# Gathered slots of a recommendation tower: ranked by first use, written in place, spread over five runs

## The edit

- The slots are ranked by where the field is first used as a side (formerly by field number). The sides are listed as first and then second members of the "and" pairs, then the "or" pair.
- Each slot is gathered straight into its place in `iv` and transposed there, in place; the rows of `iv` now stand in another order within a partition, and views (`by_block`) reorder them where they are read.
- The 28 quarter gathers start in five runs, each behind an event: slots 0 and 1 once the "not" rows are transposed, 2 and 3, 4, 5, and 6 each later.
- A side waits for as many slots as its place in the ranking can need (2, 4, 5 or 6), not for all seven.
- The chunks of the pairs' first half come in `PAIR_ORDER`; the chunks with the "and" sides of low rank are ahead.
- Weight chunks 1, 2 and 3 are held until one, three and four "not" gathers have been issued; formerly chunk 2 was held for four issued and chunk 3 for the last one landed.
- The indexing of the sides moves behind chunk 3 on VectorE, the sums of the remaining rows move to other chunks, and there is one warm-up matmul fewer.

```diff
-WARM = 5
+WARM = 4
...
+ROWS_FIRST = {1: 1, 2: 3, 3: 4}
+PAIR_ORDER = [(0, kk, n) for kk, n in [(0, 0), (0, 1), (1, 0), (1, 1), (0, 2), (1, 2), (2, 0), (2, 1),
+                                       (2, 2), (3, 2), (3, 0), (0, 3), (3, 1), (1, 3), (2, 3), (3, 3)]]
+PAIR_ORDER += [(1, kk, n) for kk in range(KC) for n in range(4)]
+def pair_acc(half, n):
+    return 3 * half + (0 if n < 2 else 2)
...
-        return C_PAIR + half * 4 * KC + 4 * (KC - 1) + (1 if which < 2 else 3)
+        return C_PAIR + max(i for i, (h, kk, n) in enumerate(PAIR_ORDER) if h == half and (n < 2) == (which < 2))
...
-SIDES_AT = {15: [(0, 0), (2, 0), (1, 0), (3, 0)], 16: [(4, 0), (5, 0)],
-            19: [(0, 1), (2, 1)], 20: [(1, 1), (3, 1)], 21: [(4, 1), (5, 1)]}
+SIDES_AT = {15: [(0, 0), (2, 0), (1, 0), (3, 0)], 18: [(4, 0)],
+            19: [(0, 1), (2, 1)], 20: [(1, 1), (3, 1)], 21: [(4, 1)], 23: [(5, 0)], 28: [(5, 1)]}
+SIDE_LIST = (0, 2, 1, 3, 4, 5)
+SLOTS_BY_SIDE = {0: 2, 2: 2, 1: 4, 3: 4, 4: 5, 5: 6}
...
-REST_AT = {19 + 3 * slot: slot for slot in range(ALL_SLOTS)}
+REST_AT = {10: 0, 11: 1, 16: 2, 17: 3, 22: 4, 28: SLOTS, 40: SLOTS + 1, 41: 5, 44: 6}
+REST_NO = {slot: n for n, slot in enumerate(REST_AT.values())}
+INDEX_SIDES_AT = 3
...
-SLOT_AT = {4: 0, 5: 1, 7: 2, 9: 3, 11: 4, 12: 5, 13: 6}
+SLOT_AT = {7: 0, 8: 1, 12: 2, 14: 3, 18: 4, 23: 5, 26: 6}
...
-LOADS_AT = {18: "top", 24: "a1"}
+LOADS_AT = {8: "top", 24: "a1"}
...
-                eng.wait_ge(slot_turned, SLOTS)
+                eng.wait_ge(slot_turned, SLOTS_BY_SIDE[i])
...
-            chunk(1)
-            sp.dma_start(bias_sb[:], bias).then_inc(bias_in, 16)
-            for c in range(2, CHUNKS):
-                if c == 2:
-                    sp.wait_ge(not_gathers, 2 * NOTS)
-                elif c == 3:
-                    sp.wait_ge(not_gathered[NOTS - 1][1], 16)
+            for c in range(1, CHUNKS):
+                if c in ROWS_FIRST:
+                    sp.wait_ge(not_gathers, ROWS_FIRST[c])
                 chunk(c)
+                if c == 3:
+                    sp.dma_start(bias_sb[:], bias).then_inc(bias_in, 16)
...
             for slot in range(SLOTS):
-                n = NOTS + slot
-                if n >= GATHER_RING:
-                    m = n - GATHER_RING
-                    if m < NOTS:
-                        pool.wait_ge(turned, TURN_NO["not", m, 1] + 1)
-                    else:
-                        pool.wait_ge(slot_turned, m - NOTS + 1)
+                if slot == 0:
+                    pool.wait_ge(turned, TURN_NO["not", NOTS - 1, 1] + 1)
+                elif slot == 2:
+                    pool.wait_ge(x_lo, SPLIT_NO["hid", NOTS - 1, 1] + 1)
+                elif slot == 4:
+                    pool.wait_ge(tanh_written, NOTS)
+                elif slot == 5:
+                    pool.wait_ge(biased, BIASED_NO["tanh", NOTS - 1, 1] + 1)
+                elif slot == 6:
+                    pool.wait_ge(x_lo, SPLIT_NO["side", 5, 0] + 1)
                 for g in range(GROUPS):
                     nc.gpsimd.indirect_dma_start(
-                        gather_rows[:, n % GATHER_RING, g * QUARTER:(g + 1) * QUARTER], None, quarters,
+                        iv[:, slot, g * QUARTER:(g + 1) * QUARTER], None, quarters,
                         bass.IndirectOffsetOnAxis(quarter_idx[:, g, slot:slot + 1], 0), engine_sem=slot_gathers
-                    ).then_inc(gathered[n % GATHER_RING], 16)
+                    ).then_inc(gathered[slot], 16)
...
+            opened = set()
+            for i, (half, kk, n) in enumerate(PAIR_ORDER):
+                c, a, side = C_PAIR + i, A_PAIR + pair_acc(half, n), n % 2
+                first, last = a not in opened, c == acc_last_chunk(a)
+                opened.add(a)
+                if n < 2:
+                    chunk(c, [(("side", 2 * pair + side), kk, a + pair, first, last) for pair in range(2)])
+                else:
+                    chunk(c, [(("side", 4 + side), kk, a, first, last)])
...
+            step(V.tensor_tensor(side_pick, onehot[:, NOTS:F, :], over(first_weight, 2, [P, SIDES, F]), ALU.mult))
+            step(V.tensor_reduce(first_use[:], side_pick.rearrange("p s f -> p f s"), AX.X, ALU.min))
+            step(V.scalar_tensor_tensor(out=first_use[:], in0=first_use[:], scalar=float(2 * F), in1=iota,
+                                        op0=ALU.mult, op1=ALU.add))
+            step(V.tensor_tensor(before, over(first_use[:], 1, [P, F, F]), over(first_use[:], 2, [P, F, F]), ALU.is_lt))
+            step(V.tensor_tensor(before, before, over(other[:], 1, [P, F, F]), ALU.mult))
...
+            V.tensor_reduce(unused[:, 0:1], in_slot[:, SLOTS - 1, :], AX.X, ALU.add)
             step(V.tensor_reduce(quarter_idx_f[:], quarter_of, AX.X, ALU.add))
             V.tensor_copy(quarter_idx[:, :, 0:SLOTS - 1], quarter_idx_f[:, :, 0:SLOTS - 1])
-            V.tensor_tensor(quarter_idx[:, :, SLOTS - 1], quarter_idx_f[:, :, SLOTS - 1],
-                            quarter_idx_f[:, :, SLOTS - 2], ALU.max).then_inc(slots_ready, 1)
+            step(V.tensor_scalar(unused[:, 1:2], unused[:, 0:1], -1.0, 1.0, ALU.mult, ALU.add))
+            V.scalar_tensor_tensor(out=quarter_idx[:, :, SLOTS - 1], in0=quarter_idx_f[:, :, SLOTS - 2],
+                                   scalar=unused[:, 1:2], in1=quarter_idx_f[:, :, SLOTS - 1],
+                                   op0=ALU.mult, op1=ALU.add).then_inc(slots_ready, 1)
...
+                dve.wait_ge(gathered[slot], 16 * GROUPS)
+                V.transpose(iv[:, slot, :], iv[:, slot, :]).then_inc(slot_turned, 1)
...
-            index_sides()
...
+                if c == INDEX_SIDES_AT:
+                    index_sides()
```

More of the change, by code:

```diff
@@ L103 @@
     2: [("not", 1, 1)],
-    5: [("hid", 0, 0), ("hid", 1, 0)],
+    6: [("hid", 0, 0), ("hid", 1, 0)],
     9: [("hid", 0, 1), ("hid", 1, 1)],
     13: [("tanh", 0, 0), ("tanh", 1, 0)],
-    18: [("tanh", 0, 1), ("tanh", 1, 1)],
-    33: [("and", 0, 0)],
-    34: [("or", 0, 0)],
+    19: [("tanh", 0, 1), ("tanh", 1, 1)],
+    36: [("and", 0, 0)],
+    37: [("or", 0, 0)],
     52: [("and", 0, 1)],
@@ L161 @@
 EVAC_NO = {step: n for n, step in enumerate(EVAC)}
-EVAC_AT = {30: (8, 9), 46: (11, 12)}
+EVAC_AT = {32: (8, 9), 46: (11, 12)}
 COPIES_AT = {4: [("hid", 0, 0), ("hid", 1, 0)], 8: [("hid", 0, 1), ("hid", 1, 1)],
@@ L174 @@
             ("z", 0, 0): A_Z, ("z", 0, 1): A_Z + 1, ("z", 0, 2): A_Z + 1, ("top", 0, 0): A_T1, ("top", 0, 1): A_T1}
-RELU_AND_AT = {30: 0, 46: 1}
-SUM_AND_AT = {31: 0, 47: 1}
+RELU_AND_AT = {32: 0, 46: 1}
+SUM_AND_AT = {33: 0, 47: 1}
 ROW_TURNS = [t for t in TURNS if t[0] != "not"]
@@ L204 @@
 GROUPS = ROWS // LANE
-GATHER_RING = 3
-SLOT_AT = {4: 0, 5: 1, 7: 2, 9: 3, 11: 4, 12: 5, 13: 6}
+SLOT_AT = {7: 0, 8: 1, 12: 2, 14: 3, 18: 4, 23: 5, 26: 6}
 I_IDS, I_FIELDS, I_BASE, I_IOTA, I_GROUP = (F * i for i in range(5))
 I_QBASE = I_GROUP + GROUPS * F
-I_BEFORE = I_QBASE + F
-I_SLOT = I_BEFORE + F * F
+I_FIRST = I_QBASE + F
+I_SLOT = I_FIRST + SIDES
 NSMALL = I_SLOT + ALL_SLOTS
-LOADS_AT = {18: "top", 24: "a1"}
+LOADS_AT = {8: "top", 24: "a1"}
 def build_tower(nc, table, small, weights, bias, bias_a1, z_bias, w_dense, dense, b_top2, w_top3, identity, out):
@@ L230, in build_tower @@
         iv_flat = iv[:].rearrange("p f n -> p (f n)")
-        gather_rows = sb("gather_rows", [P, GATHER_RING, H])
-        rest = gather_rows[:, 0, :]
-        z_sum = gather_rows[:, 1, :]
+        not_rows = sb("not_rows", [P, NOTS, H])
+        rest = not_rows[:, 0, :]
+        z_sum = not_rows[:, 1, :]
         row_buf = sb("row_buf", [P, ROW_RING, HALF])
@@ L248, in build_tower @@
         other = sb("other", [P, F])
+        first_use = sb("first_use", [P, F])
         rank = sb("rank", [P, F])
+        unused = sb("unused", [P, 2])
         in_slot = sb("in_slot", [P, ALL_SLOTS, F])
@@ L287, in build_tower @@
         not_gathered = [[sem(f"not_gathered{i}{h}") for h in range(2)] for i in range(NOTS)]
-        gathered = [sem(f"gathered{i}") for i in range(GATHER_RING)]
+        gathered = [sem(f"gathered{slot}") for slot in range(SLOTS)]
         turned = sem("turned")
@@ L320, in x_part, with by_block @@
             first, n = span(split)
-            return x_hl[:, X_OF[split[:2]], part, first:first + n]
+            part = x_hl[:, X_OF[split[:2]], part, first:first + n]
+            return part.rearrange("p (k g l) -> p k g l", g=GROUPS, l=LANE) if split[0] == "side" else part
+        def by_block(rows):
+            return rows.rearrange("p (g k l) -> p k g l", g=GROUPS, l=LANE)
         def wait_acc_read(eng, a):
@@ L357, in split_source @@
             if kind == "side":
-                return iv_flat[:, bass.ds(bases[i] * H + half * HALF, HALF)]
+                return by_block(iv_flat[:, bass.ds(bases[SIDE_LIST.index(i)] * H, H)])[:, half * HT:(half + 1) * HT]
             first, n = span(split)
@@ L408, in _ @@
                 for i in range(NOTS):
```

(60 more changed lines are left out.)

## The computation

```python
e = stack([tbl_f[ids[:, f]] for f in range(8)], axis=1)      # (1024, 8, 1024)
t = tanh(relu(e[:, not_idx] @ Wn1 + bn1) @ Wn2 + bn2)        # not_idx = [2, 3]
iv = e.at[:, not_idx].set(t)
def pair_fuse(pairs, W1, b1, W2, b2):                        # W1: (2048, 1024)
    v = concatenate([iv[:, pairs[:, 0]], iv[:, pairs[:, 1]]], axis=-1)
    return relu(v @ W1 + b1) @ W2 + b2
and_out = pair_fuse([[0, 1], [2, 3]], ...)
or_out = pair_fuse([[4, 5]], ...)
z = (and_out.sum(1) + or_out.sum(1) + iv[:, 6] + iv[:, 7]) / 5
h = relu(concatenate([z, dense_ctx], 1) @ W_top1 + b_top1)   # 1040 -> 512
y = relu(h @ W_top2 + b_top2) @ W_top3                       # 512 -> 256 -> 1
```

## Where the time went without the edit

| | before |
|---|---|
| median of 3 runs (lowest to highest) | 182.69 us (181.25 to 190.53) |
| profiled execution, its own time | 182.35 us |
| its span, slowest core (5) | 180.5 us |
| spans of the 8 cores | 175.1 to 180.5 us |
| TensorE matmul busy | 161.5 us (89%) |
| VectorE busy | 134.8 us (75%) |
| ScalarE busy | 96.4 us (53%) |
| GpSimd busy | 35.3 us (20%) |
| DMA, mean rate of the core | 232 GB/s |

### Profiler output for the unedited kernel

One profiled execution on the slowest core, in us unless ns is written; L12 is line 12 of the kernel. 1 busy time (PEld: TensorE's weight loads), 2 busy tenths in 40 slices (PEclk: granted clock), 3 DMA queues, 4 the chain that ended last, 5 costly groups with the idle time before them and its releaser, 6 DMA issues.

```text
span 180.5 us, 2139 instructions; the slowest of 8 cores (175.1 to 180.5 us)
## 1 busy us (share of the span) xinstructions
PE 161.5 (89%) x704; PEld 127.6 (71%) x704; DVE 134.8 (75%) x174; ACT 96.4 (53%) x124; POOL 35.3 (20%) x36
## 2 busy tenths in 40 slices
PE   6769749997079999999999999999999999979993
PEld 2258438885067888888888887888888888857662
DVE  4655476993049966996999998899967797978702
ACT  3253435370047239967974439285372975958420
POOL 1887850688407300000000000000000000000000
PEclk9999987999657999999999999999999999999999
DMA  4977999999806893999446997757998679994000
GB/s 56 306 193 217 304 331 307 342 321 240 327 1 154 198 280 114 263 259 373 153 155 222 318 346 292 226 200 242 304 334 296 217 215 372 291 336 180 0 0 4
DMA packets 12515, 41.90 MB, mean 232 GB/s; under 512 B 1972, under 2 KB 2375, under 8 KB 12504
## 3 DMA queue, kind: packets, MB, share of 16 engines
q1 hardware_dynamic: 10840, 37.04, 63.8%
q0 software_dynamic: 1664, 4.72, 9.9%
HBM read 41.75 MB, written 0.00 MB: 231 GB/s over the span
## 4 chain that ended last, share of the span: by engine, by line
PE 55%; DMA 13%; DVE 8%; issue 8%; another core or an unknown queue 6%; ACT 5%; POOL 2%; SPq 2%; ACTq 1%; DVEq 0%
PE psum L475 49%; DMA w_raw<-in_weights 11%; DVE w_hl L726 5%; PE psum L451 4%; ACT w_hl L573 3%; POOL gather_rows L409 2%; SPq L374 2%; DMA small_i<-in_small 1%; DMA gather_rows<-in_table,idx 1%; PE psum L544 1%; ACT row_buf L599 1%; DVE row_buf L790 1%; DVE iv L797 1%; DVE turned_sum L780 1%
## 5 line engine op out<-in xcount | busy, mean ns | idle before, releaser
L475 PE MATMUL psum<-w_hl,x_hl 128*128 128x512 f32 x600 | 144.1, 399 | 4.0 <-issue 3.6
L475 PEld LDWEIGHTS psum<-w_hl,x_hl 128*128 128x128 f32 x600 | 113.9, 192 | 28.9 <-issue 5.3
L726 DVE TENSOR_TENSOR w_hl<-w_raw,w_hl 128x1024 fp32r<-128x1024 f32 x69 | 81.9, 1222 | 25.8 <-ACT w_hl L573 25.1
L573 ACT ACTIVATE w_hl<-w_raw 128x1024 fp32r<-128x1024 f32 x69 | 70.5, 1052 | 27.5 <-DMA w_raw<-in_weights 15.4
L425 POOL DMA_INDIRECT gather_rows<-in_table,quarter_idx x28 | 30.2, 1080 | 20.7 <-DVE iv L797 13.7
L599 ACT ACTIVATE row_buf<-psum 128x512 f32<-128x512 f32 (+1 forms) x15 | 7.3, 529 | 18.0 <-remote 10.7
L451 PE MATMUL psum<-ident,row_buf 128*128 128x128 f32 x60 | 9.6, 297 | 8.2 <-ACT row_buf L599 7.9
L451 PEld LDWEIGHTS psum<-ident,row_buf 128*128 128x128 f32 x60 | 7.5, 151 | 11.5 <-ACT row_buf L599 9.9
L743 DVE TENSOR_TENSOR x_hl<-psum,x_hl 128x256 fp32r<-128x256 f32 (+1 forms) x10 | 5.0, 528 | 11.1 <-ACT x_hl L587 6.7
L812 DVE SCALAR_TENSOR_TENSOR gather_rows<-iv,remain_slot,gather_rows 128x1024 f32<-128x1024 f32 x8 | 10.2, 1281 | 0.0
L587 ACT ACTIVATE x_hl<-turned_sum 128x512 fp32r<-128x512 f32 x6 | 3.7, 632 | 11.7 <-DVE turned_sum L780 11.7
(11 more groups left out here) (61 smaller groups left out, 34.1 us busy)
## 6 DMA issues: line engine op xcount, KB each, us to landing
w_raw<-in_weights SPq DMA_DIRECT2D x69, 512.0 KB
bias_row<-in_bias_a SPq DMA_DIRECT2D x1, 512.0 KB, 7.5
gather_rows<-in_table,quarter_idx POOLq DMA_INDIRECT x28
w_top_sb<-in_w_top SPq DMA_DIRECT2D x1, 128.0 KB
small_i<-in_small SPq DMA_DIRECT2D x1, 72.5 KB, 2.0
ident<-in_identity SPq DMA_DIRECT2D x1, 64.0 KB
gather_rows<-in_table,idx POOLq DMA_INDIRECT x4
w_dense_sb<-in_w_dense SPq DMA_DIRECT2D x1, 34.0 KB
```

Of the source, the lines that this page charges most:

```text
L475: mm = nc.tensor.matmul(acc(a), x_hl[:, X_OF[key], x, k * P:(k + 1) * P], w_hl[:, c % HL_RING, w, cols], start=start and x == 0 and t == 0 ...
L573: nc.scalar.activation(w_hl[:, c % HL_RING, 0, :], w_raw[:, c % RAW_RING, :], ACT.Copy).then_inc(w_hi, 1)
L726: V.tensor_tensor(w_hl[:, c % HL_RING, 1, :], w_raw[:, c % RAW_RING, :], w_hl[:, c % HL_RING, 0, :], ALU.subtract).then_inc(w_lo, 1)
```

## On the chip

New time over old: 1.0455, so slower.

| | before | after |
|---|---|---|
| median (lowest to highest) | 182.16 us, 4 runs (181.25 to 190.53) | 190.28 us, 4 runs (189.15 to 190.44) |
| ratio after to before, 95% interval | | 1.0455 (1.0392 to 1.0518) |
| profiled execution, its own time | 182.35 us | 189.15 us |
| span, slowest core | 180.5 us (core 5) | 187.3 us (core 0) |
| spans of the 8 cores | 175.1 to 180.5 us | 181.1 to 187.3 us |

The change made the kernel 4.5% slower. One of the four executions before (190.53 us) fell into a slower state that some executions show, with a lower clock on some of the cores; the ratio leaves it out.

The account below looks back on a forecast made before the run. TensorE was taken to bound the steady state, with winnable time before 75 us. Of at most 12.3 us, 1.4 and about 3 us were kept back, leaving 7.9: 182.7 - 7.9 = 174.8, say 175.0 us, range 170.5 to 180.5.

Parts of the forecast that it names:

- 12.3 us that could come back on the slowest core: Core 5, at most: 6.7 us idle behind ScalarE's late copy, 2.8 us lost clock, 2.8 us waiting for the third weight chunk.
- an early wait: Core 5's 2.81 us TensorE idle for the third chunk of weights; half of it, 1.4 us, was kept as remaining.
- about 3 us for a slot that VectorE now meets too early: Loss allowed for slots 2 and 3: gathers start at chunk 9, eight issues of about 1.2 us, transposed at 12 and 14.
- other way: Gathers land 7 us behind issue, VectorE stops at slot 2 and slots 4 to 6, about 184 us; no chance of its own.
- loss of clock: Core 5 before, behind the long stop: clock 0.50 then 0.87 for 10 us, about 2.8 us of matmul time lost.
- third weight chunk: Core 5 before: TensorE idles 2.81 us because the chunk is held until all four first gathers are issued.
- a copy of ScalarE that came 10.68 us late: Core 5 before, in the thick of the gather burst: no named releaser, TensorE idles 6.74 us, counted as winnable.

## Review

### Why the prediction was wrong

The forecast was 175.0 us from 182.7; measured were 190.3 us from 182.2.

**The main cause** is one wait that the change brought in, in front of the last of the seven slots (slot 6). Its gather is started behind the split of the first half of side 5 (the second member of the "or" pair), at chunk 23, and VectorE transposes the slot at chunk 26. Between the two lie 3.3 us (94.62 to 97.89), while the gather needs 10.95 us from its first issue to the transposition (94.62 to 105.57). VectorE stops for 7.68 us on the slowest core. TensorE idles 8.76 us there and 7.28 to 8.76 us on all eight, and then runs ten microseconds at a mean clock of 0.73, another 2.7 us. With that gather started right behind slot 5's the kernel took 181.6 us in place of 190.3, a ratio of 0.992 in place of 1.045. With the gather left as late as it was and only the transposition moved to chunk 40 it took 180.2 us, ratio 0.991. So what costs is that VectorE stands in front of the slot, not the transfer. And this slot has no use in the run: the inputs name six fields outside "not", so slot 6 repeats slot 5 and is multiplied by zero.

The Trainium skill, page "TensorE: Matmul & The Clock Gate", section "Architectural detail: the array is 16× 32×32, not 1× 128×128", says that the queues of ScalarE and VectorE are strictly first in, first out. The trace agrees: right behind the transposition VectorE does two weight splits in 2.32 us whose high parts ScalarE had finished by 103.92 us, and which did not pass it.

**The step that failed.** The prediction took 12.3 us that could come back on the slowest core, kept 1.4 us of an early wait, and took off "about 3 us for a slot that VectorE now meets too early", meant for slots 2 and 3. That last term was mis-sized: the waits in front of too early slots cost 14.2 us. Slots 2 and 3 cost 4.4 of them (176.5 us with them started at chunk 6 and slot 6 set free, against 181.6 with slot 6 set free alone), and slot 6, for which the sum had nothing, 9.8 us; each of the two is uncertain by about 2 us. The distance of slot 6 was in the same two tables: three chunks, as for slot 2. By the prediction's own figures (issues of about 1.2 us, and a landing 7 us behind, which it used only for its other way) four gathers need about 12 us, an estimate near the 10.95 measured.

**The other way** was named: the gathers land late, VectorE stops at slot 2 and again at slots 4 to 6, about 184 us. The mechanism was right for slots 2 and 6 and wrong for 4 and 5, in front of which VectorE shows no wait on any core. Its price was 6 us too low. It names no loss of clock behind a stop, which was 2.7 and 2.0 us here, though the sum had charged the kernel before with one. And 184 us lies within 2% of 182.7, so even this way did not stand for the outcome that came; a slower kernel by over 2% had a chance of 0.06.

**What was right, and what was only near.** Before, TensorE idled 2.81 us on the slowest core (core 5) for the third weight chunk, and 6.74 us behind a copy of ScalarE that came 10.68 us late for no named reason. Neither is in the trace after, on any core. Core 5 reaches chunk 13 11.9 us earlier, close to the 12.3 us. But other cores had less to win (core 0 gains 1.1 us up to chunk 13 and had a stop of 4.75 us behind it), and the time is that of the slowest of eight. With slot 6 set free and slots 2 and 3 earlier the ratio is 0.967, which is 176.2 us on the 182.16 of before: 6 us came back, not the 10.9 that the sum has without its 3 us. So that 176.2 lies near the 175.0 forecast does not bear out the sum: there a gain taken too high and a loss of 3 us that this kernel hardly has happen to cancel in part. That the difference between the cores makes up the whole of the missing gain is not shown. The gain was there; the waits that the change brought in took it, and 8 us more.

**What stays open** is what ScalarE waits for in its unnamed stop. Into the two longest (core 5 before, core 7 with all gathers in one run) no transfer of instructions to the core falls. It occurred on two of eight cores of the kernel before (10.68 and 6.50 us), on one of eight with all gathers in one run (20.16 us, and 0.25 us on another), and on none in the traces of the changed kernel and of the four variants of it whose gathers are spaced. Taking out nothing but the waits between the gathers brought one core to 190 us or more in each of four executions, so the unbroken run of gathers brings it about, if the three that were not traced are of the kind of the one that was. In the two longest the core's DMA traffic had run out 0.5 and 2.7 us before ScalarE went on. By which way the gathers hold it up, no run shows.

### What to carry to other kernels

When a transfer is held back behind an event, write down two times for it: from the event to the place where an in-order engine takes the data, and from the first issue to the landing as the trace shows it under load. Where the first is shorter, the engine stops with all its other work behind it, whether or not anyone needs the data. Slack can be bought by moving the consumer: taking the data 14 chunks later gave as much here as starting the gather earlier, while 5 chunks later gave only about half of that (185.7 us). And a loss found on the slowest core is a bound for that core only: ask what the next slowest has to win before it goes into the sum.

### What the runs showed of the hardware that was not expected

- **Gathers take long to land among other traffic.** The last quarter gather of slot 6 was transposed 4.35 us after its issue had ended (101.22 to 105.57), and 6.4 us after (104.44 to 110.80) where TensorE and the weights went on. The Trainium skill, page "DMA: Bandwidth & Descriptors", section "Anatomy of one DMA — SWDGE (gpsimd) path", gives a fit of 2.0 us plus bytes over 436,000 per us; for the 128 KB of one quarter gather that is an estimate of 2.3 us. The measured times are about two to three times that, with weights and three other gathers on the way; which of them lengthens it was not tested.
- **GpSimd's issue of a gather has two lengths.** Of the 224 issues on the eight cores of the changed kernel, the 48 during which VectorE stood idle took 0.95 us at most (99.02 and 100.27 us on core 0). The 48 that took over 1.7 us all lay beside a weight split of VectorE (94.62 and 96.74 us there, and three of the four with the transposition at chunk 40). But 18 of the 83 beside a split were short as well, so the split alone doesn't decide it, and no run varied it.
- **A single core can stop for 20 us with no transfer, semaphore or instruction named as the cause.** In the traced execution with all gathers in one run core 7 ended at 192.5 us and the seven others by 174.0 us, and the kernel's time is that core's.
